# Another order of the blocks in a main-loop step of a local-attention kernel, with the drain rewritten in that order

## The diff under test

Each engine's list in `step` gets another order, and some blocks another lag: on GpSimd k_normal goes from at(1) to at(2), low_and_tables and q_sine from at(0) to at(1), x_low from at(-1) to at(0), p_normal from at(2) to at(3); on ScalarE k_copy from at(1) to at(2), qk_root and v_copy from at(0) to at(1), ffn_root from at(6) to at(7); on VectorE attention_add from at(5) to at(6). TensorE keeps every lag. The blocks themselves are unchanged. The drain is written anew for what the loop now leaves undone.

```diff
--- before.py
+++ after.py
@@ -980,16 +980,17 @@
                                                 rd1[:, t % 2, :].unsqueeze(2).broadcast_to([P, NH, NM]), ALU.mult).then_inc(d_n, 1)
 
                     def step(at):
+                        run(k_normal, at(2))
+                        run(low_and_tables, at(1))
+                        run(k_sine, at(1))
+                        run(x_low, first_half(at(0)))
+                        run(q_sine, at(1))
                         run(q_normal, at(1))
-                        run(k_sine, at(1))
-                        run(k_normal, at(1))
-                        run(low_and_tables, at(0))
-                        run(q_sine, at(0))
-                        run(x_low, first_half(at(-1)))
-                        run(p_normal, at(2))
+                        run(p_normal, at(3))
                     pipeline(step, -1, N_UNITS)
 
-                    k_sine(unit(61)); q_normal(unit(61)); k_normal(unit(61)); p_normal(unit(60)); own_normal(0); own_normal(1)
+                    k_normal(unit(60)); low_and_tables(unit(61)); k_sine(unit(61)); q_sine(unit(61)); q_normal(unit(61))
+                    p_normal(unit(59)); k_normal(unit(61)); p_normal(unit(60)); own_normal(0); own_normal(1)
                     p_normal(unit(61)); own_normal(2); own_normal(3); own_normal(4)
 
                 @block.scalar
@@ -1123,32 +1124,33 @@
                         nc.scalar.copy(p1T[:, t % 2, :, :], psum[:, 2 * 512:4 * 512].rearrange("p (n c) -> p n c", n=PAIRS)).then_inc(d_pT, 1)
 
                     def step(at):
+                        run(k_copy, at(2))
+                        run(k_halo, at(1))
+                        run(qk_root, at(1))
+                        run(ffn_root, tile(at(7)))
                         run(gelu, tile(at(8)))
+                        run(k_square, at(0))
                         run(w_high_part, at(0))
-                        run(k_halo, at(1))
+                        run(v_copy, at(1))
+                        run(o_copy, at(4))
+                        run(xn_copy, tile(at(7)))
                         run(q_square, at(0))
-                        run(exponent, at(2))
-                        run(k_square, at(0))
                         run(x_high, first_half(at(-1)))
                         run(q_copy, at(1))
-                        run(xn_copy, tile(at(7)))
+                        run(exponent, at(2))
                         run(p_copy, at(3))
-                        run(k_copy, at(1))
-                        run(ffn_root, tile(at(6)))
-                        run(o_copy, at(4))
-                        run(qk_root, at(0))
-                        run(v_copy, at(0))
                     y_copy()
                     pipeline(step, -1, 1)
                     y_fold_copy()
                     pipeline(step, 1, N_UNITS)
 
-                    k_halo(unit(61)); o_copy(unit(58)); exponent(unit(60)); q_copy(unit(61)); xn_copy(unit(55))
-                    p_copy(unit(59)); own_exponent(0); k_copy(unit(61)); gelu(unit(55)); p_copy(unit(60)); o_copy(unit(59))
-                    exponent(unit(61)); own_exponent(1); own_p_copy(0); ffn_root(unit(57)); o_copy(unit(60)); own_exponent(2)
-                    own_p_copy(1); xn_copy(unit(57)); p_copy(unit(61)); own_exponent(3); gelu(unit(57)); own_p_copy(2)
-                    ffn_root(unit(59)); o_copy(unit(61)); own_exponent(4); xn_copy(unit(59)); own_p_copy(3)
-                    ffn_root(unit(61)); gelu(unit(59)); xn_copy(unit(61)); own_p_copy(4); gelu(unit(61))
+                    k_copy(unit(60)); ffn_root(unit(55)); k_halo(unit(61)); qk_root(unit(61)); v_copy(unit(61))
+                    xn_copy(unit(55)); exponent(unit(60)); o_copy(unit(58)); p_copy(unit(59)); q_copy(unit(61))
+                    own_exponent(0); gelu(unit(55)); k_copy(unit(61)); ffn_root(unit(57)); o_copy(unit(59)); p_copy(unit(60))
+                    own_exponent(1); exponent(unit(61)); xn_copy(unit(57)); o_copy(unit(60)); own_p_copy(0); own_exponent(2)
+                    p_copy(unit(61)); own_p_copy(1); own_exponent(3); gelu(unit(57)); ffn_root(unit(59)); own_p_copy(2)
+                    o_copy(unit(61)); own_exponent(4); xn_copy(unit(59)); own_p_copy(3); ffn_root(unit(61)); gelu(unit(59))
+                    xn_copy(unit(61)); own_p_copy(4); gelu(unit(61))
 
                 @block.vector
                 def _(dve):
@@ -1338,39 +1340,38 @@
                         last.then_inc(fin_add, 1)
 
                     def step(at):
+                        run(hidden, tile(at(8)))
+                        run(attention_add, tile(at(6)))
+                        run(ffn_normal, tile(at(7)))
                         run(maximum, at(2))
-                        run(hidden, tile(at(8)))
+                        run(k_rotate, at(0))
+                        run(ffn_add, tile(at(8)))
                         run(ffn_moments, tile(at(6)))
                         run(ffn_aggregate, tile(at(6)))
                         run(subtract, at(2))
-                        run(ffn_normal, tile(at(7)))
+                        run(q_rotate, at(0))
                         run(ffn_variance, tile(at(6)))
-                        run(ffn_add, tile(at(8)))
-                        run(q_rotate, at(0))
                         run(squares, at(0))
+                        run(guard, at(0))
                         run(denominators, at(2))
-                        run(attention_add, tile(at(5)))
+                        newton(at(0), tile(at(6)))
                         run(reciprocals, at(2))
-                        run(guard, at(0))
-                        run(k_rotate, at(0))
-                        newton(at(0), tile(at(6)))
                     pipeline(step, -1, N_UNITS)
 
-                    ffn_normal(unit(55)); maximum(unit(60)); newton(None, None); subtract(unit(60)); own_maximum(0)
-                    own_subtract(0); denominators(unit(60)); reciprocals(unit(60)); attention_add(unit(57))
-                    own_denominators(0); own_reciprocals(0); ffn_moments(unit(57)); own_maximum(1); hidden(unit(55))
-                    maximum(unit(61)); subtract(unit(61)); own_subtract(1); ffn_add(unit(55)); denominators(unit(61))
-                    own_denominators(1); own_reciprocals(1); reciprocals(unit(61)); ffn_aggregate(unit(57))
-                    ffn_variance(unit(57)); own_maximum(2); own_add(0); own_subtract(2); newton(None, unit(57))
-                    ffn_normal(unit(57)); newton(None, None); own_maximum(3); own_subtract(3); attention_add(unit(59))
-                    own_denominators(2); own_add(1); own_reciprocals(2); own_denominators(3); own_reciprocals(3)
-                    own_maximum(4); ffn_moments(unit(59)); hidden(unit(57)); ffn_aggregate(unit(59)); own_subtract(4)
-                    ffn_variance(unit(59)); ffn_add(unit(57)); newton(None, unit(59)); ffn_normal(unit(59)); fin_add_x(0)
-                    newton(None, None); own_denominators(4); own_add(2); own_reciprocals(4); attention_add(unit(61))
-                    fin_add_x(1); ffn_moments(unit(61)); ffn_aggregate(unit(61)); ffn_variance(unit(61))
-                    newton(None, unit(61)); ffn_normal(unit(61)); hidden(unit(59)); own_add(3); newton(None, None)
-                    newton(None, None); newton(None, None); fin_add_x(2); ffn_add(unit(59)); fin_add_x(3); hidden(unit(61))
-                    own_add(4); ffn_add(unit(61)); fin_add_x(4)
+                    ffn_normal(unit(55)); newton(None, None); attention_add(unit(57)); maximum(unit(60)); subtract(unit(60))
+                    own_maximum(0); denominators(unit(60)); own_subtract(0); ffn_moments(unit(57)); reciprocals(unit(60))
+                    ffn_aggregate(unit(57)); ffn_variance(unit(57)); own_denominators(0); hidden(unit(55)); own_reciprocals(0)
+                    own_maximum(1); ffn_add(unit(55)); own_subtract(1); newton(None, unit(57)); newton(None, None)
+                    maximum(unit(61)); ffn_normal(unit(57)); subtract(unit(61)); own_denominators(1); denominators(unit(61))
+                    own_reciprocals(1); reciprocals(unit(61)); own_maximum(2); own_subtract(2); own_denominators(2)
+                    own_add(0); own_reciprocals(2); own_maximum(3); own_subtract(3); attention_add(unit(59))
+                    own_denominators(3); ffn_moments(unit(59)); hidden(unit(57)); own_add(1); own_reciprocals(3)
+                    ffn_aggregate(unit(59)); ffn_variance(unit(59)); own_maximum(4); ffn_add(unit(57)); own_subtract(4)
+                    newton(None, unit(59)); newton(None, None); ffn_normal(unit(59)); own_denominators(4); own_reciprocals(4)
+                    own_add(2); fin_add_x(0); attention_add(unit(61)); ffn_moments(unit(61)); fin_add_x(1)
+                    ffn_aggregate(unit(61)); ffn_variance(unit(61)); fin_add_x(2); newton(None, unit(61)); newton(None, None)
```

(36 more changed lines are left out.)

## The computation

```python
for i in range(DEPTH):            # DEPTH = 6, HEADS = 16, DIM_HEAD = 64, WINDOW = 32
    x = attn_layer(shift_tokens(x), Wqkv[i], q_scale[i], k_scale[i], Wo[i]) + x
    x = ffn_layer(shift_tokens(x), ln_g[i], ln_b[i], W1[i], b1[i], W2[i], b2[i]) + x
# attn_layer: q, k, v = split(x @ Wqkv); q = l2norm(q) * qs; k = l2norm(k) * ksc; rotary on q and k
#             softmax(q k^T * 8 + mask) over the own window of 32 and the one before, times v, then @ Wo
# ffn_layer:  layernorm; a, gate = split(xn @ W1 + b1); (a * gelu(gate)) @ W2 + b2
```

## Where the time went without the edit

| what | us |
| --- | --- |
| median of 3 runs (lowest, highest) | 723.36 (721.78, 730.62) |
| the profiled execution, its time | 721.55 |
| its span, slowest core | 719.8 |
| busy: TensorE matmul, VectorE, ScalarE, GpSimd | 660.5, 593.2, 553.3, 458.7 |
| share of TensorE in the chain that ended last | 70% |
| rotate on VectorE (L1177), two operations | 0.691 and 0.681 |
| reduction of the squares (L1247) | 1.209 |
| rotate's addition on GpSimd (L959, L931) | 1.278, 1.284 |
| normalisation on GpSimd (L925, L938, L973) | 1.043, 1.042, 1.043 |
| copies and squares of 128x512 on ScalarE (L1030, L1074) | 0.589, 0.586 |

### Its profile

How to read it: one execution, slowest core, us unless ns; L and a number is a source line. 1 busy time by engine, 2 the same in 40 slices (tenths; PEclk the granted TensorE clock), 3 DMA queues, 4 the chain that set the end, 5 groups by cost and what they waited for, 6 DMA issues and landing times.

```text
span 719.8 us, 26905 instructions; the slowest of 8 cores (715.8 to 719.8 us)
## 1 busy us (share of the span) xinstructions
PE 660.5 (92%) x10189; PEld 537.9 (75%) x10189; DVE 593.2 (82%) x1498; ACT 553.3 (77%) x1207; POOL 458.7 (64%) x457
## 2 busy tenths in 40 slices
PE   0789989777999999999999999999999999999997
PEld 0467679656777788888888888888788887877686
DVE  4865546568999899989999999988999998999984
ACT  1834544257788899889998899988999888888765
POOL 0410035179986788887888888788788866666331
PEclk9989999779999999999999999999999999999999
DMA  7500010122243332253322533225322422222200
GB/s 198 118 1 1 2 31 4 61 74 75 61 118 91 89 91 61 63 153 95 92 74 67 153 98 103 58 67 166 86 76 60 120 61 61 61 61 60 61 6 16
DMA packets 41553, 53.89 MB, mean 75 GB/s; under 512 B 13012, under 2 KB 19154, under 8 KB 41426
## 3 DMA queue, kind: packets, MB, share of 16 engines
q1 hardware_dynamic: 41426, 52.17, 26.3%
HBM read 19.31 MB, written 0.33 MB: 27 GB/s over the span
## 4 chain that ended last, share of the span: by engine, by line
PE 70%; DVE 4%; issue 4%; ACT 3%; POOL 0%; DVEq 0%; ACTq 0%; POOLq 0%
PE psum L1511 9%; PE psum L1498 9%; PE psum L1420 8%; PE psum L1380 7%; PE psum L1389 6%; PE psum L1382 6%; PE psum L1381 6%; PE psum L1458 4%; PE psum L1396 3%; PE psum L1481 3%; PE psum L1470 3%; PE psum L1414 2%; DVE ss L1247 1%; PE psum L1551 1%; PE psum L1475 1%
## 5 line engine op out<-in xcount | busy, mean ns | idle before, releaser
L1177 DVE TENSOR_TENSOR rc<-psum,tab 128x512 f32<-128x512 f32 x124 | 85.7, 691 | 20.4 <-ACT sq L1030 9.5
L959 POOL TENSOR_TENSOR rc<-rc,rs 128x512 f32<-128x512 f32 x62 | 79.3, 1278 | 35.2 <-DVE rs L1177 35.2
L925 POOL TENSOR_TENSOR qkn<-rc,r 128x512 f32<-128x512 f32 x62 | 64.7, 1043 | 53.3 <-DVE r L1301 53.3
L1380 PE MATMUL psum<-wqkv_hi,xs_hi 128*128 128x512 f32 x186 | 85.8, 461 | 7.2 <-DVE rs L1177 5.8
L1177 DVE TENSOR_TENSOR rs<-psum,tab 128x512 f32<-128x512 f32 x124 | 84.4, 681 | 0.0
L931 POOL TENSOR_TENSOR rc<-rc,rs 128x512 f32<-128x512 f32 x62 | 79.6, 1284 | 0.3 <-DVE rs L1177 0.3
L973 POOL TENSOR_TENSOR e<-e,rden 128x512 f32<-128x512 f32 x62 | 64.7, 1043 | 21.8 <-DVE rden L1268 21.8
L1382 PE MATMUL psum<-wqkv_hi,xs_lo 128*128 128x512 f32 x186 | 75.1, 404 | 0.0
L1247 DVE TENSOR_REDUCE ss<-sq 128x16 f32<-128x1024 f32 x62 | 75.0, 1209 | 0.0
L1381 PE MATMUL psum<-wqkv_lo,xs_hi 128*128 128x512 f32 x186 | 74.5, 400 | 0.0
L1067 ACT COPY pT<-psum 64x512 f32<-64x512 f32 x124 | 72.0, 580 | 1.0 <-PE psum L1470 0.2
(11 more groups left out here) (197 smaller groups left out, 1699.0 us busy)
## 6 DMA issues: line engine op xcount, KB each, us to landing
v<-vtok SPq DMA_DIRECT2D x186, 128.0 KB, 2.4
stage<-in_L_ffn_Wqkv SPq DMA_DIRECT2D x36, 256.0 KB, 3.9
v<-vtok SPq DMA_DIRECT2D x124, 64.0 KB, 2.0
wo_sb<-in_L_ffn_Wo SPq DMA_DIRECT2D x6, 512.0 KB, 5.4
w_sb<-in_L_ffn_W SPq DMA_DIRECT2D x6, 341.0 KB, 4.5
xtok<-in_hidden SPq DMA_DIRECT2D x2, 512.0 KB, 6.6
consts<-in_constants SPq DMA_DIRECT2D x1, 849.0 KB, 10.0
w_sb<-in_L_ffn_W SPq DMA_DIRECT2D x6, 128.0 KB
```

The source lines that it names most:

```text
L959: nc.gpsimd.tensor_tensor(whole, whole, rs[:, u.half, 0, :, :, :].rearrange("p h f d -> p (h f d)"), ALU.add)\
L1177: last = nc.vector.tensor_tensor(out, by_head, tab[:, u.layer % 2, i, u.t:u.t + 1, :].rearrange("p t (f d) -> p t f d", f=2) .broadcast_to ...
L1380: nc.tensor.matmul(out_bank, xs_hi[:, u.slot, :], wqkv_hi[:, lb, c], start=True, stop=False)
```

## Forecast, written ahead of the run

The prediction took TensorE to bound the loop at 17.23 us a tile. From 723.4 us it took 3 us for the loop (29 tiles at 0.1 us) and 1 us for the drain, giving 719 us, range 704 to 734.

## On the chip

The edit cost 2.1% of the run time.

| | before | after |
| --- | --- | --- |
| median, us (4 runs each) | 722.57 | 739.15 |
| the profiled execution, its time | 721.55 | 736.59 |
| its span, slowest core | 719.8 | 734.8 |
| TensorE busy | 660.5 (92%) | 648.5 (88%) |
| VectorE busy | 593.2 (82%) | 601.8 (82%) |

The ratio of after to before is 1.0214, with a 95% interval of 1.0186 to 1.0242. The kernel became slower by 2.1%, clear of the noise; whether by more than 2% the interval doesn't settle. The medians here take in every run, and the ratios leave out runs in which the cores of one die had a lower clock, as one of the changed kernel (753.37 us; its others took 736.59 to 739.75 us).

What follows compares the result with a forecast made beforehand.

Steps and rivals of the forecast that it cites:

- TensorE sets the pace in the loop before: Main loop before the change: one tile takes 17.23 us, with TensorE busy 117.37 of 120 us at full clock.
- the 0.38 us that the prediction counted as free for a better order: TensorE's visible idle time per loop tile before; a perfect order would give back about 11 us over roughly 29 tiles.
- No instruction is added or removed, so the order matters through waits between engines: Whole kernel: work stays the same; VectorE and ScalarE have about 9 to 11% spare, so only waits between engines change.
- The new cycle is 17.0 to 17.3 us a tile: Loop across ScalarE, VectorE and TensorE, from q_project through gelu, hidden and scores back to q_project: 17.0 to 17.3 against 17.23 us.
- 0.1 us less a tile, 29 tiles, -3 us: Main loop: each tile gets 0.1 us shorter, 3 us saved over 29 tiles.
- p_turn and q_turn have operands normalised a step earlier, TensorE is relieved: TensorE in the loop: these turns get operands a step earlier, one reason given for relief; no separate size.
- The drain saves 1 us: Drain after 680 us, TensorE busy 34.48 of 39.80 us: its new order may save 1 us.
- The way named to the slower side: Loop: hidden, waiting for gelu, delays subtract through scores some 0.6 us a tile, 17 us in all, giving 741 us.
- A time slower by over 2%: Whole kernel: the outcome of slowing by more than 2%, given chance 0.13.

## Review

### Why the prediction was wrong

**The main cause.** The new order closes a loop across three engines that is longer than TensorE's own work on a tile. It runs from hidden (VectorE's product of value and gelu) through VectorE's blocks of the odd step to the rotates of q (6.4 us), through v_project, k_project, scores and weighted (the sum over the values) on TensorE (4.0 us), and through ScalarE's list from o_copy, which copies weighted's result out of PSUM, to gelu (7.1 us, one table load of 1.28 us among it), back to hidden: 17.5 us, the period of an ordinary tile, against 17.23 us before. At each of the three handovers the next engine stood idle for it (1.48, 0.42 and 0.92 us). The loop took 0.3 us more in each tile of the main loop. Another 0.8 to 1.0 us came in each of five tiles in which a VectorE operation of 0.2 us was held beside one of GpSimd, four of them in this same loop. Together with 1.0 us in the first tile that is the 13.8 us which the loop lost, out of 15.0 us of the span.

Two runs show that the loss hangs on gelu and its table loads. With Identity for Gelu and the two table loads around it taken out, the changed kernel fell from 739.15 to 706.85 us (31 us by the ratios to the kernel before), the kernel before only from 722.02 to 707.96 us: the difference between the orders was gone. With the order of before TensorE had 70% of the chain, and two loads of 1.28 us a tile cost about 14.1 / 29 = 0.5 us of it; most of them ran beside TensorE's work. These runs took out both loads at once and do not show through which blocks the loop runs; the blocks named above are read from the trace.

- **"TensorE sets the pace in the loop before": nearly right.** 24 of 26 tile periods there are 17.2 us with TensorE busy 117.37 of 120 us. But in every tile TensorE stood idle for 0.24 to 0.26 us and began ffn_out 0.10 to 0.11 us after hidden ended, so hidden behind gelu was already the limit, by a quarter of a microsecond. Of the 0.38 us that the prediction counted as free for a better order, most was this wait. After the change TensorE was busy 110.47 of 120 us, with a quarter of the chain.
- **"No instruction is added or removed, so the order matters through waits between engines": right.** There are 10189 matmuls, 1498 VectorE and 1207 ScalarE instructions both times.
- **"The new cycle is 17.0 to 17.3 us a tile": the step that failed.** The prediction named the blocks and this range, without the terms between. It followed the cycle from VectorE's subtract to exponent, p_copy, k_copy and scores. The measured loop leaves VectorE one block later: after subtract come the two operations of q's rotate (0.68 and 0.61 us), v_project waits for them because q and v share a bank, and k_project and scores stand behind it. And the prediction began ScalarE's part at q_square, where the stretch without a gap begins with o_copy, which waits for weighted of the same step. With those it is 17.55 us in the trace. The difference is 0.3 us a tile, enough to settle the sign here.
- **"0.1 us less a tile, 29 tiles, -3 us": wrong in sign.** Measured over 26 tile periods: 462.99 - 449.22 = +13.8 us, 0.53 us a tile. Of it 6.3 us lie in 20 ordinary tiles (0.3 us each), 6.5 us in five tiles at 18.4 to 18.6 us (1.3 us each), 1.0 us in the first.
- **The long tiles were in no term.** In four of the five the guard of the squares' sum, 0.2 us otherwise, took 1.3 us: it began 0.01 to 0.03 us after an addition of GpSimd had begun and ended with it, and it stood in the chain, since gelu stands in ScalarE's queue behind qk_root, which waits for the guard. In the fifth the last operation of newton took 0.93 us and not 0.15, and ended 0.02 us after a multiplication of GpSimd. In the kernel before no guard of the loop took more than 0.39 us, since it began later in an addition or beside none. That it begins just after one is a matter of 0.1 us: with attention_add moved ahead of hidden it came in one tile more, and that tile was long too (18.5 us). The Trainium skill, "SBUF — State Buffer", section "Who interferes with whom", says that VectorE and GpSimd share a pair of SBUF ports as an exclusive lock, that a tensor_scalar can take it where its operands allow a two-port mode, and that the one that issues second fully blocks. The trace agrees: 1.31 us beside a GpSimd addition of 1.29 us, 0.22 us where that was already ending, and in the kernel before 0.12 to 0.14 us where GpSimd did nothing. That the lock is the reason is that page's; the runs show the times.
- **"p_turn and q_turn have operands normalised a step earlier, TensorE is relieved": of no use.** Those were not what TensorE waited for before either. k_copy's wait for its turn (19.4 us in the loop before) is gone as intended, but it was ScalarE's and not TensorE's.
- **"The drain saves 1 us": wrong, small.** From the last loop tile's hidden to the end it is 62.3 us against 60.8 us.
- **The way named to the slower side was near.** It had hidden waiting for gelu behind the table load, and 741 us; measured were 739.15 us. That the numbers are so close is in part luck. The idle time before hidden did grow, from 0.9 to 1.5 us a tile. But it named scores as the one that waits, at 0.6 us in every tile; in the trace weighted waits up to 1.8 us for hidden and v_project 0.4 us for the rotates, and the loss is 0.33 us in most tiles. And it counted nothing for the long tiles, which bring 6.5 us of the loss. A time slower by over 2% was given a chance of 0.13; what came is 2.1% slower, 1.9 to 2.4% by its interval.

**What was not the cause.** The largest new wait of TensorE, weighted for hidden (24.2 us in the loop), looks like the whole loss. With hidden reading another bank and the wait gone, the kernel took 739.04 us and its ordinary tile about 17.55 us: nothing was won. Nor was the idle time before hidden (1.48 us, for gelu) room to fill. With attention_add and maximum put into it the kernel took 758.52 us; with attention_add alone the ratio to before was 1.0168, the tile 17.40 us and not 17.54, and 0.50 of its 0.58 us came back as a wait for k_square, which stands behind gelu's second table load.

The table load itself costs what the Trainium skill says for it in "ScalarE: Activation LUTs", section "What ACT_TABLE_LOAD costs", as far as the load goes: about 1283 ns there, 1.28 us in every row here. The page adds a drain of about 1380 ns to each switch; here gelu starts 0.01 to 0.02 us after its load ends, and the load starts within 0.05 us of the end of qk_root, so the measurement shows no such time, and the sums here count only the load.

**What stays open.** No edit of the order alone gave the loss back, so which of the moved blocks makes the loop is not settled. Putting gelu ahead of k_halo and qk_root (which takes the inverse root of the norms) shortened ScalarE's part from 7.1 to 6.4 us, but newton and reciprocals, which had to move with it, then lengthened VectorE's from 6.4 to 7.0 us, k_project waited 0.84 us, and the guard was held for 0.56 to 1.30 us in nearly every tile: 767.45 us. Only with newton moved in both steps is there a pair that differs in gelu's place alone: 788.37 us with gelu in front, 821.40 us without, both far above the changed kernel. So gelu's place matters there by 31 us, and what it is worth in the changed kernel itself isn't shown. The row that points to the next trial is o_copy's wait of 0.92 us for weighted, 17.0 us in the loop and absent before, when o_copy stood behind p_copy and k_copy; that block was not moved back in any run.

### What to carry to other kernels

In a software pipeline over several engines, add up the loop that returns to its own start a tile later, engine by engine, with every block that stands in each queue between its entry and its exit, and compare that with the busiest engine's work; a reorder that leaves all work in place can still lose when the loop becomes the longer of the two. A new wait in the trace is not yet a cause: take it away alone, and if the time stays, look for the loop behind it. A block that waits for something of the same step (here o_copy for weighted) holds back every block behind it in its queue; what moving it would have given no run here shows. And look before the change as well: an engine that is busy for 98% of the time can already stand under a loop that is a little longer than its own work.

### What the hardware showed

- A VectorE operation of 128x16 elements in SBUF (the guard) took 1.29 to 1.32 us where it started just after a GpSimd addition of 128x512, and in the kernel before 0.12 to 0.14 us where GpSimd did nothing. Where it started later in such an addition, it ended 0.02 to 0.04 us after it (0.23 to 0.39 us long in the kernel before).
- hidden with one large operand in PSUM took 0.86 us in three instructions (0.33 to 0.35 us each). With both in SBUF it took 2.0 to 3.5 us in the loop, with single instructions up to 1.35 us, while GpSimd was running its own; with it and the lower clock after the longer waits the kernel took 802 us. The same section of the Trainium skill, "SBUF — State Buffer", "Who interferes with whom", says that a VectorE instruction with two SBUF inputs contends with a GpSimd instruction that reads SBUF, and the trace agrees.
- Soon after an idle stretch of 3.16 us of TensorE in that kernel, a projection matmul took 0.77 us and not 0.48. The granted clock was 0.64 in these 2.5 us, between the levels of 1.2 and 2.4 GHz and nearer to the lower, and 0.92 in the mean over 120 us. A wait in the loop can so cost more than its own length. In the changed kernel itself, with waits of TensorE of up to 1.8 us, the granted clock was 1.00 from 180 to 640 us.
